# The opening of a one-core block kernel rearranged: halves on two engines, weights taken from PSUM, idle transposes tied to VectorE's progress

## The edit

All of it lies in the opening, but for two helpers that group 0 and 1 use. Group 0's x comes in two transfers, half on SyncE's queue and half on ScalarE's, and `wmod` is issued after them. Normalising, modulating by `mod` and gating group 0 are split between ScalarE (first half) and VectorE (second half), into two PSUM banks where both read at once. The steps of the rates of A (`rate_step`, 31 of them) and of group 1's deviations (`deviation_step`, 12) are laid one by one between other chains of small operations. The scans read their first operand from PSUM. Router work on VectorE begins at `aff_ps`, with the h2 copy ahead of the router on ScalarE. For the first four chunks silu writes to `g_ring` and VectorE multiplies by the spread weights in PSUM, without ScalarE's copy to `cw_b`. The idle transposes wait for marks on VectorE (`beat`, `pulse`), and their numbers are others. Some steps of group 1's decay are moved between group 0's second moments.

```diff
-        BUSY = (12, 2, 3, 1, 3, 2, 34, 0, 22, 2, 6, 14)
+        BUSY = (12, 8, 3, 18, 2, 6, 4, 4, 4, 6, 5, 3, 4)
...
         @block.sync
         def _(sync):
             sync.sem_inc(out_done, 16)
-            sync.dma_start(wmod_sb[:], wmod).then_inc(wmod_in, 16)
+            sync.dma_start(x_sb[:, 0, 0:TL // 2], x_v[0, :, 0:TL // 2]).then_inc(x_half, 16)
             for h in range(2):
                 sync.dma_start(wk[h * N:(h + 1) * N, 0:1], A_log.rearrange("(n o) -> n o", o=1)).then_inc(A_in, 16)
+            sync.dma_start(wmod_sb[:], wmod).then_inc(wmod_in, 16)
             sync.dma_start(x_sb[:, 1], x_v[1]).then_inc(x_in[1], 16)
             sync.dma_start(WB_sb[:], WB).then_inc(WB_in, 16)
-            sync.dma_start(Wd_sb, Wd.rearrange("o d -> d o")).then_inc(Wd_in, 16)
-            sync.dma_start(bd_sb[:], bd.rearrange("(o n) -> o n", o=1).broadcast_to([P, 1])).then_inc(bd_in, 16)
-            for h in range(2):
-                sync.dma_start(bB_sb[h * N:(h + 1) * N, :], bB.rearrange("(n o) -> n o", o=1)).then_inc(bB_in, 16)
...
+            load_up(sync, 1)
...
+            def silu_first(ch):
+
+                act.wait_ge(up_done, chunks(0, ch))
+                nc.scalar.activation(g_ring[:, place_of(ch)], up_ps[slot(ch)][:], ACT.Silu).then_inc(s_done, 1)
+
+            def normalise_first(ln_done, ln, xn, done):
+
+                act.wait_ge(ln_done, 1)
+                for t in range(TL // 2):
+                    nc.scalar.activation(xn[:, t], x_sb[:, 0, t], ACT.Identity, scale=ln[:, 0, t:t + 1],
+                                         bias=ln[:, 1, t:t + 1]).then_inc(done, 1 if t == 0 else TL - 1)
+
+            def modulate_first(dst, bank, scale_row, bias_row, done):
+
+                nc.scalar.activation(dst[:, 0:S], bank[:, 0:S], ACT.Identity, scale=mod[:, scale_row, 0:1],
+                                     bias=mod[:, bias_row, 0:1]).then_inc(done, 2)
+
+            act.dma_start(x_sb[:, 0, TL // 2:TL], x_v[0, :, TL // 2:TL]).then_inc(x_in[0], 16)
             act.dma_start(c_sb[:], c).then_inc(c_in, 16)
             act.wait_ge(ident_done, 2)
...
+            normalise_first(ln1_done, ln1, xn1, xn1_done)
             act.wait_ge(mod_done, 1)
-            norm1(0)
+            act.wait_ge(xn1_ps, 1)
+            modulate_first(h1T, T_ps, CA, SA, h1_done)
             act.wait_ge(bd_in, 16)
             step_size(0, up_ps[2])
...
-            normalise2(0)
-            norm2(0)
+            act.wait_ge(y_ps, 1)
+            modulate_first(uT, Q_ps, GA, BOGA, u_done)
+            split_down(1)
+            split_down(2)
+            normalise_first(ln2_done, ln2, xn2, xn2_done)
+            act.wait_ge(xn2_ps, 1)
+            modulate_first(h2T, T_ps, CB, SB, h2_done)
+            act.wait_ge(h2_half, 1)
+            hand_over_tokens(0)
+            act.wait_ge(aff_read, 1)
             router(0, up_ps[3])
-            hand_over_tokens(0)
-            for k in range(NP // 2, NP):
-                split_down(k)
+            split_down(3)
             silu_part(0, 0)
             shared_hi(0)
             for ch in range(1, 4):
-                silu_part(0, ch)
-            spread_first(1, Q_ps)
+                silu_first(ch)
             hand_over_weights(0, up_ps[3])
-            spread_first(2, T_ps)
-            spread_first(3, Q_ps)
-            silu_part(0, 4)
-            spread_first(4, T_ps)
+            silu_first(4)
             for ch in range(5, LAG):
                 silu_part(0, ch)
             for ch in range(1, PARTS):
...
+
+            def beat():
+
+                beats.append(chain["n"])
+
+            def normalise_first(done, ln, xn, half):
+
+                dve.wait_ge(done, 1)
+                for t in range(TL // 2, TL):
+                    nc.vector.tensor_scalar(xn[:, t], x_sb[:, 0, t], ln[:, 0, t:t + 1], ln[:, 1, t:t + 1],
+                                            ALU.mult, ALU.add).then_inc(half, 1)
+
+            def modulate_first(dst, bank, scale_row, bias_row, half):
+
+                nc.vector.tensor_scalar(dst[:, S:2 * S], bank[:, S:2 * S], mod[:, scale_row, 1:2], mod[:, bias_row, 1:2],
+                                        ALU.mult, ALU.add).then_inc(half, 1)
 
...
@@ -834,8 +868,8 @@
             def state_c_and_out(g):
 
                 settle()
-                link(nc.vector.tensor_tensor(dB[:], dB[:], V1, ALU.mult))
-                nc.vector.tensor_tensor_scan(V1, dB[:], zeros[:], 0.0, ALU.add, ALU.add).then_inc(sum_done, 1)
+                link(nc.vector.tensor_tensor(V2, dB[:], V1, ALU.mult))
+                nc.vector.tensor_tensor_scan(V1, V2, zeros[:], 0.0, ALU.add, ALU.add).then_inc(sum_done, 1)
...
             def router_top(g):
 
-                dve.wait_ge(az_done, g + 1)
+                dve.wait_ge(aff_ps if isinstance(g, int) and g == 0 else az_done, g + 1)
...
                 dve.wait_ge(s_done, chunks(g, ch))
+                if isinstance(g, int) and g == 0 and q < FIRST:
+                    nc.vector.tensor_tensor(g_ring[:, place_of(ch)], g_ring[:, place_of(ch)],
+                                            (T_ps if ch % 2 == 0 else Q_ps)[:], ALU.mult).then_inc(g_done, 1)
+                    return
                 need(dve, down_done, ring_down(g, ch))
                 nc.vector.tensor_tensor(g_ring[:, place_of(ch)], up_ps[slot(ch)][:],
                                         cw_b[:, q % SLOTS, place * GT:(place + 1) * GT], ALU.mult).then_inc(g_done, 1)
@@ -982,100 +1020,147 @@
 
             LN2_HI, LN2_LO = 0.693359375, -2.12194440e-4
 
...
+            def rate_step(k):
+
+                if k > 0:
+                    after(rate_mark[0])
+                if k == 0:
+                    ins = nc.vector.scalar_tensor_tensor(W(1), W(0), -1.0, W(0), ALU.mult, ALU.max)
...
+            def deviation_step(k):
+
+                v, y, m = v1, y1, a1
+                after(ln_mark[0])
+                if k == 0:
+                    ins = nc.vector.tensor_scalar(v, mv1[:, :, 1], LN_EPS, None, ALU.add)
...
+                ln_mark[0] = mark(ins)
+
+            def first_deviations():
+
+                ln_mark[0] = chain["n"]
+                deviation_step(0)
+                deviation_step(1)
+                dve.wait_ge(csT_ps, 1)
+                nc.vector.tensor_copy(cs_T[:], Q_ps[:, 0:BATCH]).then_inc(csT_done, 1)
+                deviation_step(2)
+                dve.wait_ge(A_in, 32)
+                rate_step(0)
+                for k in range(1, 9):
+                    deviation_step(k + 2)
+                    rate_step(k)
+                deviation_step(11)
+                rate_step(9)
+
+            def first_step_size():
 
                 size = up_ps[2][:, TL:2 * TL]
                 dve.wait_ge(sps_done, 1)
                 dve.wait_ge(z_done, 1)
-                settle()
                 z = mark(nc.vector.scalar_tensor_tensor(z_sum, size, 1.0, sp[:, 2], ALU.add, ALU.add))
-                r = mark(nc.vector.scalar_tensor_tensor(W(5), W(4), 1.0, W(11), ALU.add, ALU.mult))
+                rate_step(23)
...
                 after(d)
-                d = mark(nc.vector.scalar_tensor_tensor(p_sb[:], p_sb[:], EXP2_C[0], V1, ALU.add, ALU.mult))
+                d = mark(nc.vector.scalar_tensor_tensor(V2, p_sb[:], 1.0, V2, ALU.add, ALU.mult))
+                beat()
...
-                d = mark(nc.vector.tensor_tensor_scan(Ct[:, 1:S], dA[:, 0:S - 1], zeros[:, 0:S - 1], 1.0,
+                d = mark(nc.vector.tensor_tensor_scan(Ct[:, 1:S], V2[:, 0:S - 1], zeros[:, 0:S - 1], 1.0,
...
+                dve.wait_ge(b_done, 1)
+                mark(nc.vector.scalar_tensor_tensor(dB[:], V2, -1.0, s_sum[:], ALU.add, ALU.mult))
...
-                mark(nc.vector.scalar_tensor_tensor(dB[:], dA[:], -1.0, up_ps[3][:, 0:S], ALU.add, ALU.mult))
...
-            dve.wait_ge(x_in[0], 16)
-            moments1_a(0)
+            dve.wait_ge(x_half, 16)
+            for t in range(TL):
+                if t == TL // 2:
+                    dve.wait_ge(x_in[0], 16)
+                last = nc.vector.bn_stats(stats1[:, t], x_sb[:, 0, t])
+            mark(last)
             moments1_b(0)
-            dve.wait_ge(csT_ps, 1)
-            nc.vector.tensor_copy(cs_T[:], Q_ps[:, 0:BATCH]).then_inc(csT_done, 1)
-            settle()
-            dve.wait_ge(A_in, 32)
-            rates_and_deviations1()
+            first_deviations()
+            normalise_first(ln1_done, ln1, xn1, xn1_half)
+            rate_step(10)
             dve.wait_ge(mod_ps, 1)
             m = Q_ps[:, 0:6 * BATCH].rearrange("p (r b) -> p r b", b=BATCH)
-            link(nc.vector.tensor_copy(mod[:, 0:6], m))
+            copied = mark(nc.vector.tensor_copy(mod[:, 0:6], m))
+            rate_step(11)
+            after(copied)
             for r in (CA, CB):
                 last = nc.vector.tensor_scalar(mod[:, r], mod[:, r], 1.0, None, ALU.add)
             last.then_inc(mod_done, 1)
-            dve.wait_ge(x_in[1], 16)
-            moments1_a(1)
```

(148 more changed lines are left out.)

227 lines of the change are left out of this document (123 added, 104 removed).

## The computation

```python
mod = (silu(c) @ wmod).reshape(16, 6, 1, 128)              # sa, ca, ga, sb, cb, gb
ga, gb = sign(g) * max(|g|, 0.25)
h = layernorm(x) * (1 + ca) + sa                           # x: 16 x 256 x 128, f32
# state space part, N = 64
A = -softplus(A_log); B_t = h @ WB.T + bB; Delta = softplus(h @ Wd.T + bd)
dA = exp(A * Delta); dB = (dA - 1) / (A + 1e-6) * B_t
Ct = shifted cumprod(dA); s = cumsum(dB / (Ct + 1e-6))
x = x + ga * ((Ct * Ct * s) @ Wo.T + bo)
# mixture of experts: 64 experts, 8 chosen for each token, and a shared one
h = layernorm(x) * (1 + cb) + sb
aff = h @ centroids.T; idx = top_k(aff + expert_biases, 8)
w = sigmoid(aff[idx]); w = w / sum(w); cw = scatter(w)
y = sum_e cw[e] * (silu(h @ W_up[e]) @ W_down[e]) + silu(h @ Ws_up) @ Ws_down
x = x + gb * y
```

## Baseline

| | |
|---|---|
| median of three runs | 462.15 us |
| the profiled execution | 460.89 us, span 459.1 us |
| mean granted TensorE clock | 0.978 |
| TensorE matmuls busy | 441.7 us, 96% of the span |
| VectorE busy | 379.3 us, 83% |
| ScalarE busy | 375.4 us, 82% |
| GpSimd busy | 362.1 us, 79% |
| chain that ended last | PE 85%, DVE 7%, DMA 3%, ACT 2% |

### One profiled run, no edit

One profiled execution on the slowest core, in us unless ns is written; L12 is line 12 of the kernel. 1 busy time (PEld: TensorE's weight loads), 2 busy tenths in 40 slices (PEclk: granted clock), 3 DMA queues, 4 the chain that ended last, 5 costly groups with the idle time before them and its releaser, 6 DMA issues.

```text
span 459.1 us, 9326 instructions
## 1 busy us (share of the span) xinstructions
PE 441.7 (96%) x2097; PEld 352.9 (77%) x2097; DVE 379.3 (83%) x1137; ACT 375.4 (82%) x753; POOL 362.1 (79%) x293
## 2 busy tenths in 40 slices
PE   6966899999999999999999999999999999999996
PEld 4755677877888778877887878877887878878884
DVE  5888978899889998999889997999889976845551
ACT  3645589979997889878998889878988889888884
POOL 1285396888978897888978897888878798879995
PEclk8579999999999999999999999999999999999999
DMA  7960197549763787549753877549662996379740
GB/s 171 248 180 13 37 235 190 147 109 240 190 185 99 189 184 212 154 104 247 192 162 94 219 187 201 147 109 246 174 190 58 245 236 173 103 188 255 211 117 23
DMA packets 45401, 76.50 MB, mean 167 GB/s; under 512 B 14512, under 2 KB 29120, under 8 KB 45376
## 3 DMA queue, kind: packets, MB, share of 16 engines
q1 hardware_dynamic: 40384, 74.77, 62.9%
q10 hardware_dynamic: 4992, 1.45, 1.5%
HBM read 73.05 MB, written 3.15 MB: 166 GB/s over the span
## 4 chain that ended last, share of the span: by engine, by line
PE 85%; DVE 7%; DMA 3%; ACT 2%; issue 1%; SPq 1%; POOL 1%; POOLq 0%; DVEq 0%; ACTq 0%
PE down_ps L1431 13%; PE down_ps L1434 12%; PE down_ps L1432 12%; PE up_ps L1417 12%; PE up_ps L1421 12%; PE up_ps L1418 12%; PE T_ps L1298 2%; PE Q_ps L1372 2%; DMA cw_b<-cw_d 1%; PE T_ps L1321 1%; DMA x_sb<-in_L_attn_x 1%; PE Q_ps L1357 1%; PE Q_ps L1298 1%; SPq L327 1%; POOL g_lo L420 1%
## 5 line engine op out<-in xcount | busy, mean ns | idle before, releaser
L420 POOL TENSOR_TENSOR g_lo<-g_ring,g_hi 128x512 fp32r<-128x512 f32 x256 | 329.1, 1311 | 62.3 <-ACT g_hi L543 60.1
L955 DVE TENSOR_TENSOR g_ring<-up_ps,cw_b 128x512 f32<-128x512 f32 x256 | 169.1, 684 | 46.2 <-ACT up_ps L531 24.5
L543 ACT CAST g_hi<-g_ring 128x512 fp32r<-128x512 f32 x256 | 156.9, 614 | 15.6 <-PE down_ps L1434 11.0
L531 ACT ACTIVATE up_ps<-up_ps 128x512 f32<-128x512 f32 x256 | 149.8, 586 | 2.1 <-PE up_ps L1421 0.6
L1431 PE MATMUL down_ps<-g_hi,down_lo 128*128 128x512 f32 x256 | 106.2, 415 | 0.0
L1434 PE MATMUL down_ps<-g_lo,down_hi 128*128 128x512 f32 x256 | 101.5, 397 | 0.4 <-POOL g_lo L420 0.3
L1432 PE MATMUL down_ps<-g_hi,down_hi 128*128 128x512 f32 x256 | 101.1, 395 | 0.0
L1417 PE MATMUL up_ps<-h_hi,up_lo 128*128 128x512 f32 x249 | 98.7, 396 | 0.3 <-DVE g_ring L955 0.2
L1421 PE MATMUL up_ps<-h_lo,up_hi 128*128 128x512 f32 x249 | 98.3, 395 | 0.0
L1418 PE MATMUL up_ps<-h_hi,up_hi 128*128 128x512 f32 x249 | 98.1, 394 | 0.0
L1434 PEld LDWEIGHTS down_ps<-g_lo,down_hi 128*128 128x128 f32 x256 | 48.1, 188 | 12.9 <-POOL g_lo L420 1.6
(11 more groups left out here) (271 smaller groups left out, 501.3 us busy)
## 6 DMA issues: line engine op xcount, KB each, us to landing
cw_b<-cw_d SPq DMA_DIRECT2D x252, 256.0 KB, 4.3
stage<-in_L_ffn_W_down SPq DMA_DIRECT2D x4, 512.0 KB, 3.6
x_sb<-in_L_attn_x SPq DMA_DIRECT2D x7, 256.0 KB, 4.9
out<-out_sb SPq DMA_DIRECT2D x7, 256.0 KB, 4.1
stage<-in_L_ffn_W_up ACTq DMA_DIRECT2D x4, 256.0 KB, 5.2
stage<-in_L_ffn_W_up SPq DMA_DIRECT2D x4, 256.0 KB, 5.3
cw_d<-cw_T SPq DMA_DIRECT2D x16, 64.0 KB, 2.1
wmod_sb<-in_L_wmod SPq DMA_DIRECT2D x1, 384.0 KB, 4.0
```

The lines of the kernel that those rows point to most:

```text
L420: nc.gpsimd.tensor_tensor(g_lo[:, half_slot(ch)], g_ring[:, place_of(ch)], g_hi[:, half_slot(ch)].bitcast(fp32), ALU.subtract).then_inc(lo ...
L531: nc.scalar.activation(up_ps[slot(ch)][:], up_ps[slot(ch)][:], ACT.Silu).then_inc(s_done, 1)
L543: nc.scalar.copy(g_hi[:, half_slot(ch)], g_ring[:, place_of(ch)]).then_inc(hi_done, 1)
L955: nc.vector.tensor_tensor(g_ring[:, place_of(ch)], up_ps[slot(ch)][:], cw_b[:, q % SLOTS, place * GT:(place + 1) * GT], ALU.mult).then_inc ...
```

## Timing with the edit

The kernel now needs 0.7% less time.

The changed kernel took 459.26 us (median of 4 runs, 458.60 to 460.34) against 462.64 us for the kernel before, measured with it (4 runs). The ratio is 0.993, with a 95% interval of 0.9902 to 0.9957: faster by 0.4 to 1.0%. In the profiled executions the span fell from 459.1 to 456.8 us, by 2.3 us. These executions took 460.89 and 458.60 us, each at the lower end of its kernel's times, so the traces show 2.3 us of the 3.4 us between the medians; what the other 1.1 us are isn't shown.

The account below looks back on a forecast made before the run. The prediction took group 0's opening chain through VectorE, ScalarE and TensorE as the bound: 0.5 + 0.6 + 0.8 + 0.65 + 0.6 + 0.5 - 0.8 = 2.85 us off 462.15 gives 459.3, taken as 459.1 us, range 456.5 to 462.3.

Parts of the forecast that it names:

- Shorter tails of the rates and scans from PSUM: Group 0's rates and scans in the opening: shorter tails and scans reading PSUM save an estimated 0.5 us.
- The x transfer: Start of group 0's chain: x takes 4.41 us; two halves on two queues guessed to save 0.5 us.
- Transposing behind two engines: Ahead of group 0's projections: transposing behind ScalarE's four tiles takes 1.65 us; two engines take off 0.6.
- A higher clock on the projections: Group 0's projections, 1.85 us near half clock: more idle transposes ahead may bring back half, 0.6 us counted.
- The charges: Group 0's chain: two group 1 decay steps between second moments and a third chain in the step size cost 0.8 us.
- Second normalising on two engines and the router begun at the affinities: Before group 0's routing: two tiles per engine save 0.8 us; ScalarE's copy and Abs off the path save 0.65 us.
- The steady part moves as the opening does: Behind the opening, TensorE without a pause from about 50 us: the whole steady part moves forward by what the chain loses.
- The rival, a clock kept low by the paced idle transposes: Opening and dense stretch: VectorE-paced idle transposes leave the clock low, about 464.5 us; slower by over 0.5% given 0.10.

## Review

### Why the prediction held, and which of its steps failed

The time said was 459.1 us and 459.26 was measured, and the change was faster as said. The predicted gain, a sum of 2.85 us, was near the 3.4 us between the medians and the 2.3 us between the profiled spans. But it was near by luck, because terms that were too small and terms that were too large made up for each other.

**What decided the outcome.** The kernel is faster because group 0's chain reaches its routing weights 2.14 us earlier, and the two largest parts of that are the scans fed from PSUM (1.86 us) and the earlier arrival of x (1.65 us). Splitting the normalising over two engines and taking ScalarE's copy and Abs off the path gave 0.67 + 0.70 us, and 2.8 us were lost again on the way. Two undoings bear on the large parts. With the scans' operands put back (dA and dB in SBUF, the rates in PSUM) the changed kernel lost about 2.0 us of its 3.2 us by ratio (0.9974 instead of 0.993 of the kernel before; with the intervals 0.4 to 3.6 us). With x put back into one transfer, and `wmod` ahead of it, it lost as much (0.9973; 0.5 to 3.5 us). The two are not added up: each undoing also meets waits that hide or lengthen it. Alone on the kernel before, the scans gave 0.26%, 1.2 us (0.2 to 2.3), and x in two transfers nothing that can be measured (ratio 0.9991, 0.9973 to 1.0009). The split halves, the paced idle transposes and the spread weights were never changed alone; for them there is only the comparison of the two traces.

**Shorter tails of the rates and scans from PSUM, put at 0.5 us: mis-sized.** The scans alone gave 1.86 us in the traces. Before, they took 1.77 and 1.47 us; after, 0.69 each; and 0.69 is also what a scan from SBUF took when GpSimd was idle, for group 1 in the kernel before too (at 50.94 us). So it isn't PSUM that is fast, it is the meeting with GpSimd that is slow. The prediction had looked at no row of the scans. Two scans with both inputs in SBUF, in a stretch where GpSimd splits weights from 21.8 to 31.9 us without a pause, should have been priced apart. The Trainium skill, "SBUF — State Buffer", section "Who interferes with whom", says that a VectorE instruction with two SBUF inputs contends with a GpSimd instruction that reads SBUF. The Trainium skill, "SBUF — State Buffer", section "🎯 Summary: rules for kernel authors", says that the one issued second is blocked until the first has finished. The traces agree: beside GpSimd's splits of about 2.4 us each the scan took up to 2.89 us instead of 0.69, and an operation with both inputs in SBUF 1.99 instead of 0.41; with one of the inputs in PSUM neither was held.

**The x transfer, put at 0.5 us: mis-sized.** VectorE's statistics began 1.65 us earlier. The transfer on the chain took 2.72 us instead of 4.41. The prediction also left out what stands beside x on the path: `mod`, made from `c` (which comes behind x on ScalarE's queue and was used at 3.76 us instead of 5.35) and from `wmod`, by 12 matmuls. The kernel before with x in two transfers alone shows what that can do: statistics began 1.8 us earlier, but the 12 matmuls took 2.71 us, another transpose and three idle ones followed them, and the projections came only 0.44 us earlier. How long those matmuls take (1.5 or 2.7 us) differed between two executions with the same opening, so that part of the loss isn't shown to come from the transfers.

**Transposing behind two engines, put at 0.6 us: right.** From the factors of the first layer norm to the projections it took 3.03 us before and 2.36 after.

**A higher clock on the projections, put at 0.6 us: did not come.** Group 0's projections took 1.84 us before and 1.75 after; the granted clock was 0.51 from 10 to 15 us in spite of the idle transposes ahead. The clock came back only later, for group 1's projections (1.71 us before, 1.06 after). It varies between executions: in two variants of the changed kernel that differ from it only behind this point, group 0's took 1.55 us (the down weights' first split moved behind the gate) and 1.31 us (the scans put back).

**The charges, 0.8 us for two decay steps and a third chain in the step size: too small in all.** The two decay steps of group 1 between group 0's second moments cost 0.76 us: from residual to the factors of the second layer norm 4.44 us before, 5.20 after. The third chain cost nothing: from projections to step sizes 5.00 us before, 4.94 after. Not foreseen were three other losses, about 2.1 us together. The spread of the step sizes waits behind 18 idle transposes, 3.36 us, most of them at half clock; that costs 0.4 us. VectorE stands 0.62 us for group 1's step size in the middle of the decay, by which the lead falls 0.67 us. And the gate waits 1.0 us behind a split of down weights for which ScalarE stands idle. That last one is shown: with the split moved behind the gate, state to residual fell from 3.73 to 2.73 us. The prediction had put the gate's halves on two engines and looked at no transfer behind them.

**Second normalising on two engines and the router begun at the affinities, put at 0.8 + 0.65 us: half of it came.** From the factors to the routing it took 4.55 us before and 3.85 after, 0.70 us. ScalarE's copy and Abs did leave the path. But ten idle transposes at half clock, 2.14 us, held TensorE from 35.06 to 37.20 us, the real transposes behind them took 0.21 us each, at half clock too, and behind those VectorE had four more decay steps: the affinities were made at 39.87 us, and the routing began at 40.25.

**The steady part moves as the opening does: right to a few tenths, with one exception.** There were 2.14 us of lead when the routing weights are ready, 2.3 us at the end. With x put back into one transfer, the routing weights were 1.86 us later than in the changed kernel and the end 2.7 us, so 0.8 us can come behind that point.

**The rival, a clock kept low by the paced idle transposes, put at 464.5 us: did not come as priced.** The dense stretch ran at 1.00, and the 18 idle transposes took 3.36 us where 3.9 were said. Its milder form is there: the half clock from 8 to 15 us, and in part of 35 to 40 us (0.66), is in the losses above.

### What to carry to other kernels

The first thing to carry over is a comparison. Before moving an elementwise operation or a scan on VectorE, look at its own duration beside that of the same operation elsewhere in the trace; where the two differ and GpSimd is busy in one, put one of the inputs into PSUM, on the path first. Follow a few fixed points of the chain (data there, projections, state, residual, routing) through both traces: a part that gives 1.8 us at its own place can give nothing at the next wait for another engine or queue, and a part that alone gives nothing that can be measured may be worth 2 us beside others (here the two intervals overlap, so that it isn't certain). An idle transpose meant to keep the clock up is itself work in TensorE's order: ten took 2.14 us at half clock, 24 took 3.21 us at the full one, so each costs 0.21 us instead of 0.13 there, and stands ahead of what waits.

### What the runs showed of the hardware

- A scan of 128x256 took 0.69 us alone and 1.47 to 2.89 us when both inputs were in SBUF and GpSimd worked on SBUF. How long it was held went by where it fell among GpSimd's splits: the first scan took 1.77 us in the kernel before, where it began 1.14 us into a split, and 2.89 us in the changed kernel with the scans put back, where it began as a split did.
- The clock column isn't to be trusted by itself. In the kernel before with x in two transfers it reads 1.00 in every window from 0 to 25 us, the row below among them, yet the 12 matmuls of `mod` took 2.71 us instead of 1.51, and the projections 1.84 us, as in the kernel before, where the column reads 0.50 from 10 to 25 us. Two more traces read 1.00 over such long durations: the kernel before with the scans from PSUM (2.74 and 1.84 us) and the changed kernel with x in one transfer (2.58 and 1.75 us). The Trainium skill, "TensorE: Matmul & The Clock Gate", section "Seeing it yourself", warns that the recorded events of the clock gate can be unreliable; these runs agree, and durations of like matmuls are what was compared here.

```profile
10.00:15.00 5.00, 4.40 (x20) 3.25 (x19) 3.51 (x28) 2.45 (x8) 1.30 (x5) 1.00 0.99 197
```

- Eight idle transposes instead of two ahead of the matmuls of `mod` didn't decide their speed: 1.48 us with eight in the changed kernel, 2.58 us with eight and x in one transfer; 1.51 us with two in the kernel before, and 2.74 us with two in the same kernel with only the scans changed, which come later. What did isn't settled, but an execution of the same opening can have either.
